# Score products that signal through the pass product behind them, in a Perceiver layer on one core

### Which function is being tuned?

```python
scores = jnp.einsum('bhqd,bhkd->bhqk', q, k) / jnp.sqrt(jnp.asarray(HEAD_DIM, q.dtype))
attn = jax.nn.softmax(scores, axis=-1)
out = jnp.einsum('bhqk,bhkd->bhqd', attn, v)
```

### Which lines change?

Where a pass product follows in the same step, the score product no longer signals, and its readers wait until the pass product behind it has counted. The 72 score products without a pass product behind them (the last eight of head 14, all of head 15) signal as before, with their own count.

```diff
+        ALONE = AHEAD
+
+        def wait_score(eng, h, k):
+
+            to, n = beside(h, k)
+            if to < H:
+                eng.wait_ge(p1_ready, UNITS * to + n + 1)
+            else:
+                eng.wait_ge(score_ready, k - (KT - ALONE) + 1 if h < H - 1 else ALONE + k + 1)
...
                     if h:
-                        sp.wait_ge(score_ready, KT * h)
+                        wait_score(sp, h - 1, KT - 1)
                     load_q(h + 2)
...
                     if h < H - 2:
-                        sp.wait_ge(score_ready, KT * h + (c + 1) * KT // LOADS)
+                        wait_score(sp, h, (c + 1) * KT // LOADS - 1)
                         load_keys(h + 2, u, c)
...
-                pe.matmul(score_bank(h, k)[:, :], keys[0:KM, u, k * P:(k + 1) * P], qs[0:KM, h % 3, :],
-                          start=True, stop=True).then_inc(score_ready, 1)
+                m = pe.matmul(score_bank(h, k)[:, :], keys[0:KM, u, k * P:(k + 1) * P], qs[0:KM, h % 3, :],
+                              start=True, stop=True)
+                if beside(h, k)[0] >= H:
+                    m.then_inc(score_ready, 1)
...
                 if k % 4 == 0:
                     slot_free(h, k // 4)
-                act.wait_ge(score_ready, KT * h + k + 1)
+                wait_score(act, h, k)
```

More of the change, by code:

```diff
@@ L560, in score_bank, with beside @@
             return score[(KT * h + k) % BANKS]
+        def beside(h, k):
+            n = k + AHEAD
+            return h + 1 + n // UNITS, n % UNITS
+        ALONE = AHEAD
[5 more added lines that the diff above has]
+                eng.wait_ge(score_ready, k - (KT - ALONE) + 1 if h < H - 1 else ALONE + k + 1)
         def den_bank(h):
@@ L566, in attend @@
         DEN_UNIT = DEN_AT + AHEAD - 2
-        def beside(h, k):
-            n = k + AHEAD
-            return h + 1 + n // UNITS, n % UNITS
         FIRST = 2
```

### What does the profiler show before the change?

One profiled execution on the slowest core, in us unless ns is written; L12 is line 12 of the kernel. 1 busy time (PEld: TensorE's weight loads), 2 busy tenths in 40 slices (PEclk: granted clock), 3 DMA queues, 4 the chain that ended last, 5 costly groups with the idle time before them and its releaser, 6 DMA issues. The chain is left out here.

```text
span 1432.5 us, 19442 instructions
## 1 busy us (share of the span) xinstructions
PE 1371.4 (96%) x7220; PEld 905.3 (63%) x7220; DVE 867.3 (61%) x1358; ACT 705.9 (49%) x1280; POOL 801.1 (56%) x267
## 2 busy tenths in 40 slices
PE   7999999999999999999999999999999986989999
PEld 6678888888755555555555555555555532777777
DVE  5333434343478777877888787788777503456552
ACT  4222222222257666766676676666666764431310
POOL 4000000000049998999999899999999964411441
PEclk9999999999999999999999999999999998999999
DMA  8386675757458898898989888989899554310120
GB/s 266 109 257 192 192 214 177 236 167 232 159 136 200 188 208 182 191 212 188 201 191 213 184 199 193 202 192 210 201 197 195 122 118 152 98 51 1 51 67 30
DMA packets 110562, 242.59 MB, mean 169 GB/s; under 512 B 18001, under 2 KB 51025, under 8 KB 95122
## 3 DMA queue, kind: packets, MB, share of 16 engines
q1 hardware_dynamic: 99250, 159.74, 38.1%
q0 software_dynamic: 11232, 81.79, 29.5%
HBM read 99.39 MB, written 53.61 MB: 107 GB/s over the span
## 5 line engine op out<-in xcount | busy, mean ns | idle before, releaser
L778 POOL TENSOR_TENSOR pool_sum<-prob,pool_sum 128x2048 f32<-128x2048 f32 x139 | 656.9, 4726 | 426.1 <-PE out_ps L692 399.6
L743 DVE TENSOR_REDUCE parts<-pass 128x1 f32<-128x512 f32 x952 | 580.8, 683 | 147.7 <-PE pass L664 146.2
L814 ACT ACTIVATE prob<-score 128x512 f32<-128x512 f32 x868 | 443.3, 620 | 159.5 <-PE score L679 159.4
L679 PE MATMUL score<-qs,keys 97*128 97x512 f32 x993 | 405.4, 411 | 2.7 <-PEq L85 2.5
L664 PE MATMUL pass<-keys,qs 96*128 96x512 f32 x952 | 380.1, 399 | 0.0
L679 PEld LDWEIGHTS score<-qs,keys 97*128 97x128 f32 x993 | 188.0, 190 | 149.5 <-issue 91.4
L692 PE MATMUL out_ps<-prob,vh 128*32 128x512 f32 x1792 | 212.1, 597 | 3.7 <-ACT prob L814 3.7
L664 PEld LDWEIGHTS pass<-keys,qs 96*128 96x128 f32 x952 | 182.0, 191 | 37.1 <-issue 6.9
L244 ACT ACTIVATE khi<-proj,bk_sb 128x512 fp32r<-128x512 f32 x64 | 44.1, 690 | 218.4 <-PE proj L394 218.4
L309 DVE SCALAR_TENSOR_TENSOR klo<-proj,bk_sb,khi 128x512 fp32r<-128x512 f32 x64 | 47.8, 750 | 119.3 <-ACT khi L244 119.3
L692 PEld LDWEIGHTS out_ps<-prob,vh 128*32 128x32 f32 x1792 | 48.4, 109 | 110.0 <-issue 80.7
(11 more groups left out here) (210 smaller groups left out, 1356.3 us busy)
## 6 DMA issues: line engine op xcount, KB each, us to landing
dma_sum<-prob POOLq DMA_DIRECT2D x78, 1024.0 KB, 9.1
keys<-keys_high SPq DMA_DIRECT2D x112, 256.0 KB, 7.0
keys_high<-khi SPq DMA_DIRECT2D x16, 1024.0 KB, 4.4
keys_low<-klo SPq DMA_DIRECT2D x16, 1024.0 KB, 7.8
values<-o_part SPq DMA_DIRECT2D x16, 1024.0 KB, 8.7
vh<-values SPq DMA_DIRECT2D x32, 512.0 KB, 7.1
o_part<-in_ctxT SPq DMA_DIRECT2D x15, 1024.0 KB, 10.7
keys<-keys_low SPq DMA_DIRECT2D x56, 256.0 KB, 5.9
```

The source lines that it names most:

```text
L679: pe.matmul(score_bank(h, k)[:, :], keys[0:KM, u, k * P:(k + 1) * P], qs[0:KM, h % 3, :], start=True, stop=True).then_inc(score_ready, 1)
L743: dve.tensor_reduce(parts[:, n % C, n // C:n // C + 1], pass1[n % UNIT_BANKS][:, :], AX.X, ALU.max).then_inc(part_done, 1)
L778: pool.tensor_tensor(total, four(h, q), total, ALU.add).then_inc(pool_added, 1)
L814: act.activation(one(h, k), score_bank(h, k)[:, :], ACT.Exp, scale=1.0 / math.sqrt(HD)).then_inc(exp_done, 1)
```

### How long did it take before?

| what | before |
|---|---|
| device time, median of 3 (lowest to highest) | 1438.15 us (1432.34 to 1441.03) |
| the profiled execution: its own time, its span | 1434.2 us, 1432.5 us |
| TensorE products, weight loads: busy | 1371.4 us, 905.3 us |
| VectorE, ScalarE, GpSimd: busy | 867.3 us, 705.9 us, 801.1 us |
| score products (L679), mean of one | 411 ns, 993 records |
| pass products (L664), mean of one | 399 ns, 952 records |
| exponentials into `prob` (L814), mean of one | 620 ns, 868 records |
| reductions (L743), mean of one | 683 ns, 952 records |
| products with the denominators' transfers (L714), idle ahead of them | 12.0 us over 112 |

### Faster or slower?

The kernel now needs 0.64% more time.

The changed kernel takes 1445.74 us (median of 12, 1443.35 to 1453.3) against 1437.95 us (12 runs) for the kernel before, which is 7.8 us more. The ratio on record is 1.0064 with a 95% interval of 1.0048 to 1.0081: slower by 0.6%. (The two medians by themselves give 1.0054.) The two profiled executions span 1445.5 and 1432.5 us.

A forecast was written before the change was run, and what follows sets the result against it. TensorE was taken to bound the attention stage; ScalarE's later start costs 10 to 21 us over the runs, partly hidden in a 12 us transfer wait, so 13 us net: 1451 us, range 1433 to 1465.

The forecast's parts named there:

- Cause: Attention stage: ScalarE's first exponential starts with the reduction waiting for the pass product, 0.24 us later, delaying score banks.
- The size of a run's loss: Attention stage, runs of nine or ten pairs: 0.1 to 0.2 us each, seven a head over fifteen heads, 10 to 21 us.
- a run that starts with a copy on ScalarE: Attention stage: some runs of pairs start so and lose about half of the 0.2 us.
- The plain run it worked out: Attention stage: exponential 5 ends at 711.85, so score product 8 starts near 712.07 instead of 711.86, 0.2 us late.
- What is hidden: TensorE already waits 12 us for transfers into the running sum; part of the delay hides there, leaving 13 us.
- The saving on signals: Attention stage, TensorE: leaving out the signal saves at most about 8 ns on each of 952 score products, 7 us.

### Why was the prediction right, and where it was off?

**Cause, right.** The change makes the kernel slower by 0.64% because ScalarE starts each exponential 0.24 us later, behind the pass product, and gives its score bank back that much later. With every score product signalling again, but ScalarE still waiting for the pass product, the kernel took 1443.14 us; with ScalarE's wait put back on the score product's signal as well, it took 1437.97 us, 0.9999 (0.9976 to 1.0023) of the kernel before. In the changed kernel the weight loads of score products wait 551 times for an exponential, before 11 times; with exponentials of half the length that wait fell from 109.8 to 1.7 us, and the seven runs of pairs of one head took 29.29 us against 29.26 us without the change, where with whole exponentials they took 30.52 against 29.39 us.

**Why a later start costs anything.** A run of pairs outpaces ScalarE: pairs come every 0.47 us, exponentials every 0.49 us. The bursts of value products between the runs let ScalarE catch up, and with three score banks the kernel before ended each run just ahead of the limit: in the run looked at, the ninth score product's weight load started 0.05 us behind the end of the exponential that it waits for (711.01 + 0.60 = 711.61 us), and the product still came in step with the others at 711.86 us.

```profile
711.66 0.19 PEld L679 LDWEIGHTS score<-qs,keys 97*128 97x128 f32 x1
```

The 0.24 us used up that reserve after about four pairs, and from there a pair takes 0.50 us. That is a loss per run, of which a head has seven, and not per product.

**The size of a run's loss, right in sum, by two errors that cancel.** The prediction put it at 0.2 us in a plain run and at about half of that in a run that starts with a copy on ScalarE. The plain run it worked out lost 0.13 us, the other four plain runs of that head 0.11 to 0.19 us. It had let 0.08 us pass from the end of an exponential to the weight load and 0.14 us from there to the product; in the changed kernel these are 0.05 us (711.85 + 0.60 = 712.45 to 712.50 us) and 0.10 us (712.50 to 712.60 us). Runs that start with a copy lost no less than plain ones: the one with the copy of the denominators 0.14 and 0.18 us in two heads (4.24 to 4.38 and 4.22 to 4.40 us), the one with the copy of the head's output 0.23 us (4.10 to 4.33 us). Without the transfer that hides part of it, the loss is 1.16 us a head, 0.17 us a run. Over fifteen heads this gives 17 us, within the 10 to 21 us predicted.

**What is hidden, too small.** The prediction let part of the delay vanish in the wait for the accumulating transfer and came to a net 13 us, which hides 2 to 3 us of the middle of its 10 to 21 us. The medians moved by 7.8 us. With the last transfer of each head left out of both kernels, the same change cost 16.6 us (1416.41 and 1432.99 us), so with the transfer 8.8 us of it are hidden (by the lengths of the heads, 15 x 0.76 = 11.4 us): the mis-sized term of the sum. In the trace TensorE's idle time ahead of the denominators' products falls from 12.0 to 3.0 us, and the change makes a head 0.40 us longer with the transfer and 1.16 us longer without it.

**The saving on signals, wrong.** The prediction read a difference between 0.234 us a product here and 0.227 us in the projection stage as at most 8 ns for a signal, 7 us in all. Score products without a signal keep the 0.47 us a pair in the first pairs of a run, where nothing waits, and with the signals put back and the later waits kept the kernel took 1443.14 us, not more than the 1445.74 us of the changed kernel. The difference of 8 ns has another cause, which no run here looked for. It did not matter to the sum, since the prediction had taken ScalarE to set the end of a run anyway. In the Trainium skill, "TensorE: Matmul & The Clock Gate", section "The cost: per-tile semaphore tail", matmuls of packed tiles that each increment a semaphore pay about 26 ns an increment; an estimate by that figure would be 952 x 26 ns = 25 us saved here. The trace does not agree for full-array products in a stream: the first pairs of a run take 0.47 us with the signals and 0.47 us without.

**What stays open.** The profiled pair differs by 13 us of span, 5.2 us more than the medians, and 6.7 us of the 13 lie behind the attention stage: from the last denominators' product to the end it is 1445.5 - 1195.65 = 249.9 us, against 1432.5 - 1189.31 = 243.2 us (part of the cause is below). In the other kernels in which ScalarE waits for the pass product, this stretch took 250.0 us with the signals back, 250.7 us with half exponentials and 243.3 us with the transfer left out; in those in which ScalarE waits for the score product it took 243.2 to 246.0 us. So the longer end came with the later start of ScalarE in three traces of four. With one trace of each kernel it is not shown how often it comes, nor how much of the 7.8 us it makes; the heads account for about 6 us.

### What carries over to other kernels?

A signal on a product that others wait for was not where TensorE's time went here; what counted was when the reader could start. Before readers are moved to a later signal, compare the delay with the reserve of the buffer ring: start of the reader, plus its length, plus its pace over the longest uninterrupted run, against the producer's return to the same bank. And look for a wait further on: a delay ahead of it is partly free, and here the same change cost twice as much once that wait was gone (16.6 against 7.8 us).

### What did the runs show of the hardware beside this?

Four copies of VectorE behind the attention stage, 16x128 each, took 1.92 us in the profiled execution of the kernel before and 5.65 us in that of the changed one. VectorE in the changed kernel:

```profile
1209.10 5.65 DVE L1344 COPY masked<-masked 16x128 f32<-16x128 f32 x4
```

GpSimd in the changed kernel:

```profile
1210.18 4.49 POOL L1008 TENSOR_TENSOR w_low<-w_raw,w_high 128x2048 fp32r<-128x2048 f32 x1
```

And the same two lines in the kernel before:

```profile
1201.95 1.92 DVE L1332 COPY masked<-masked 16x128 f32<-16x128 f32 x4
```

```profile
1203.83 4.51 POOL L996 TENSOR_TENSOR w_low<-w_raw,w_high 128x2048 fp32r<-128x2048 f32 x1
```

Before, the copies end 0.04 us after GpSimd's subtraction starts. After, the subtraction starts 1.08 us into them, and the last copy ends at 1214.75, just behind the subtraction's end at 1214.67. What moved is the denominators' way out to memory and back. From the last denominators' product to VectorE's first reduction it took 1199.88 - 1189.31 = 10.57 us before and 1207.03 - 1195.65 = 11.38 us after; GpSimd started 3.9 us behind that product in both. So a transfer that lands 0.8 us later stretches the copies by 3.7 us, and the two make 4.5 of the 6.7 us; the rest was not looked for. All eight kernels traced fall to one side or the other. Where the reduction started 10.1 to 10.6 us behind that product, in five, the copies took 1.92 to 2.18 us; where it started 11.2 to 11.4 us behind, in three, they took 5.65 to 5.81 us. The subtraction started 14.5 to 14.6 us behind it in all. The Trainium skill, "SBUF — State Buffer", section "Who interferes with whom", says that a VectorE copy in a two-port mode and GpSimd exclude each other for whole instructions; these rows agree with that, though no run here changed the copies or the subtraction alone.
